# Query-key products with the one-head copies taken from the keys, images in order 2, 3, 0, 1

## The edit

ScalarE writes one-head copies of the keys instead of the queries, as it already did for the Gram products, and the same copies become the weights of the query-key products, four products of 128 columns for a group in place of one of 512. Images 2 and 3 come first, from the copies that the Gram products use, each in a wide tile of its own; the copies of images 0 and 1 then take the two tiles. The second wide inverse, which lies in the first tile, is cleared after image 0's groups. The places of W, V and T between the groups, and of the work between substitution steps, move.

```diff
-        k_head, q_head = (t[:, :].rearrange("p (c h t) -> p c h t", c=CT, h=HB) for t in wide)
+        one_head = [t[:, :].rearrange("p (c h t) -> p c h t", c=CT, h=HB) for t in wide]
+        k_head = {2: one_head[0], 3: one_head[1], 0: one_head[0], 1: one_head[1]}
...
-        FIRST_PE = {11: ("W", 0), 13: ("V", 0), 16: ("T", 0), 19: ("W", 1), 21: ("V", 1), 25: ("T", 1)}
...
-        FIRST_DVE = {43: ("w", 0), 46: ("v", 0), 51: ("w", 1), 54: ("v", 1)}
+        IN_ORDER = (2, 3, 0, 1)
+        FIRST_PE = {19: [("W", 0)], 22: [("V", 0)], 25: [("T", 0)], 29: [("W", 1)], 31: [("V", 1), ("T", 1)]}
...
+        FIRST_DVE = {42: ("w", 0), 45: ("v", 0), 50: ("w", 1), 53: ("v", 1)}
...
-            between = {3: (path.sums_out, dve, 2), 7: (path.weights, dve, 2), 8: (path.weigh, dve, 2),
-                       9: (path.kk_out, dve, 2, kk), 10: (path.sums_out, dve, 3), 14: (path.weights, dve, 3),
-                       16: (path.kk_out, dve, 3, kk), 18: (path.weigh, dve, 3)}
+            between = {3: (path.sums_out, dve, 2), 6: (path.weights, dve, 2), 7: (path.weigh, dve, 2),
+                       9: (path.kk_out, dve, 2, kk), 11: (path.sums_out, dve, 3), 13: (path.weights, dve, 3),
+                       14: (path.kk_out, dve, 3, kk), 16: (path.weigh, dve, 3)}
...
-            def q_one_head(n, c):
-                if n >= 1:
-                    sc.wait_ge(s_g, (n - 1) * GROUPS + (c + 1) * GROUPS // CT)
-                for h in range(HB):
-                    last = A(q_head[:, c, h, :], q[n][:, c, :], ACT.Copy, scale=head_sum[:, h:h + 1])
-                last.then_inc(s_qh, 1)
+            def keys_one_head(n, heads, done=None):
+                for h in heads:
+                    last = A(k_head[n][:, :, h, :], k[n], ACT.Copy, scale=head_sum[:, h:h + 1])
+                if done is not None:
+                    last.then_inc(done, 1)
...
             def clear_second():
                 sc.wait_ge(path.s_kkp, NB)
+                sc.wait_ge(s_g, 3 * GROUPS)
...
             for m in range(1, NB * GROUPS):
-                n, i = divmod(m, GROUPS)
-                qk_out(n, i)
+                qk_out(IN_ORDER[m // GROUPS], m % GROUPS)
                 if m == GROUPS - 1:
+                    y_in(2)
+                    y_in(3)
+                    keys_one_head(0, range(HB), s_again)
+                if m == 2 * GROUPS - 1:
                     y_out(0)
-                if m == GROUPS + 1:
+                    sc.wait_ge(s_g, 2 * GROUPS)
+                    keys_one_head(1, range(HB), s_again)
+                if m == 3 * GROUPS - 1:
                     clear_second()
-                if n + 1 < NB:
-                    if i == GROUPS // CT:
-                        q_one_head(n + 1, 0)
-                        if n == 0:
-                            y_in(2)
-                            y_in(3)
-                    if i == GROUPS - 1:
-                        q_one_head(n + 1, 1)
...
-                mm(bank_of(m)[:, :], k[n][:, c, half], q_head[:, c, h:h + GH, half], start=True, stop=True
-                   ).then_inc(s_g, 1)
+                for j in range(GH):
+                    last = mm(bank_of(m)[:, j * P:(j + 1) * P], k_head[n][:, c, h + j, half], q[n][:, c, half],
+                              start=True, stop=True)
+                last.then_inc(s_g, 1)
...
             path.head_sums(pe, 2, sq)
             path.turn_kv(pe, 2)
-            scores(0, 0)
-            path.gram(pe, 2, k_head)
+            path.gram(pe, 2, k_head[2])
             path.head_sums(pe, 3, sq)
+            scores(2, 0)
             path.turn_kv(pe, 3)
-            path.gram(pe, 3, k_head)
+            path.gram(pe, 3, k_head[3])
```

More of the change, by code:

```diff
@@ L1428, in delta_rule @@
         s_oroot = sem("d_o_root_ready")
-        s_qh = sem("d_q_one_head_ready")
+        s_again = sem("d_k_one_head_again")
         s_g = sem("d_qk_in_psum")
@@ L1465, in place_of @@
             return c, a, g * GH
-        FIRST_PE = {11: ("W", 0), 13: ("V", 0), 16: ("T", 0), 19: ("W", 1), 21: ("V", 1), 25: ("T", 1)}
-        FIRST_ACT = {11: ("w", 0), 13: ("v", 0), 16: ("t", 0), 19: ("w", 1), 21: ("v", 1), 25: ("t", 1)}
-        FIRST_DVE = {43: ("w", 0), 46: ("v", 0), 51: ("w", 1), 54: ("v", 1)}
+        IN_ORDER = (2, 3, 0, 1)
+        FIRST_PE = {19: [("W", 0)], 22: [("V", 0)], 25: [("T", 0)], 29: [("W", 1)], 31: [("V", 1), ("T", 1)]}
+        FIRST_ACT = {19: [("w", 0)], 22: [("v", 0)], 25: [("t", 0)], 29: [("w", 1)], 31: [("v", 1), ("t", 1)]}
+        FIRST_DVE = {42: ("w", 0), 45: ("v", 0), 50: ("w", 1), 53: ("v", 1)}
         BESIDE = ("L2 b2 y3,L3 b3 y3,y3,W20 W21,W22 W23,V20 V21 w2,V22 V23,W30 v2 W31,T2 W32,t2 W33,V30 w3 V31,V32 V33,v3 T3,t3",
@@ L1486, in delta_rule, with number @@
         REST += works(LAST)
+        def number(n, i):
+            return IN_ORDER.index(n) * GROUPS + i
         def bank_of(m):
@@ L1592, in mask @@
                 heads = mq[n][:, a, c * HB + h:c * HB + h + GH, :]
-                pool.wait_ge(s_qk, n * GROUPS + i + 1)
+                pool.wait_ge(s_qk, number(n, i) + 1)
                 TT(heads, heads, causal[:, 0:P].unsqueeze(1).to_broadcast([P, GH, P]), ALU.mult).then_inc(s_mq, 1)
@@ L1603, in _ @@
             identity(lane_y[ON_POOL], 2)
-            path.one_head_pool(pool, 2, k_head)
+            path.one_head_pool(pool, 2, k_head[2])
             nc.gpsimd.memset(inv[0][:, :, :], 0.0).then_inc(s_eye, 1)
@@ L1608, in _ @@
                 subtract(pool, nc.gpsimd, ON_POOL, i)
-            for n in range(NB):
+            for n in IN_ORDER:
                 for i in range(GROUPS):
@@ L1726, in _ @@
             A = nc.scalar.activation
-            def q_one_head(n, c):
-                if n >= 1:
-                    sc.wait_ge(s_g, (n - 1) * GROUPS + (c + 1) * GROUPS // CT)
-                for h in range(HB):
-                    last = A(q_head[:, c, h, :], q[n][:, c, :], ACT.Copy, scale=head_sum[:, h:h + 1])
-                last.then_inc(s_qh, 1)
+            def keys_one_head(n, heads, done=None):
[3 more added lines that the diff above has]
+                    last.then_inc(done, 1)
             def qk_out(n, i):
-                m = n * GROUPS + i
+                m = number(n, i)
                 c, a, h = place_of(i)
@@ L1813, in _ @@
             path.squares(sc, 2, sq)
-            path.one_head_scalar(sc, 2, k_head)
-            q_one_head(0, 0)
+            path.one_head_scalar(sc, 2, k_head[2])
+            keys_one_head(3, range(0, HB // 2))
             path.norm(sc, 2)
@@ L1818, in _ @@
             path.squares(sc, 3, sq)
-            q_one_head(0, 1)
-            qk_out(0, 0)
-            path.one_head_scalar(sc, 3, k_head)
+            keys_one_head(3, range(HB // 2, HB), path.s_kh)
+            qk_out(2, 0)
             path.norm(sc, 3)
@@ L1824, in _ @@
             for m in range(1, NB * GROUPS):
-                n, i = divmod(m, GROUPS)
-                qk_out(n, i)
+                qk_out(IN_ORDER[m // GROUPS], m % GROUPS)
                 if m == GROUPS - 1:
+                    y_in(2)
+                    y_in(3)
+                    keys_one_head(0, range(HB), s_again)
+                if m == 2 * GROUPS - 1:
                     y_out(0)
-                if m == GROUPS + 1:
+                    sc.wait_ge(s_g, 2 * GROUPS)
+                    keys_one_head(1, range(HB), s_again)
+                if m == 3 * GROUPS - 1:
                     clear_second()
-                if n + 1 < NB:
-                    if i == GROUPS // CT:
-                        q_one_head(n + 1, 0)
-                        if n == 0:
-                            y_in(2)
-                            y_in(3)
-                    if i == GROUPS - 1:
-                        q_one_head(n + 1, 1)
-                if m in FIRST_ACT:
-                    what, of = FIRST_ACT[m]
-                    DO[what](of)
+                for what, n in FIRST_ACT.get(m, ()):
+                    DO[what](n)
             for what, *of in REST:
@@ L1850, in scores @@
             def scores(n, i):
-                m = n * GROUPS + i
+                m = number(n, i)
                 c, a, h = place_of(i)
                 half = slice(a * P, (a + 1) * P)
-                if i % (GROUPS // CT) == 0:
-                    pe.wait_ge(s_qh, CT * n + c + 1)
+                if i == 0 and n < 2:
+                    pe.wait_ge(s_again, n + 1)
                 if m == ALONE + 1:
@@ L1941, in carried @@
                     pe.wait_ge(s_ob, n - 1)
-                pe.wait_ge(s_mq, (n + 1) * GROUPS)
+                pe.wait_ge(s_mq, number(n, GROUPS))
                 pe.wait_ge(s_u, (n // 2 + 1) * (CHUNKS - 1))
@@ L2015, in _ @@
             path.turn_kv(pe, 2)
-            scores(0, 0)
-            path.gram(pe, 2, k_head)
+            path.gram(pe, 2, k_head[2])
             path.head_sums(pe, 3, sq)
+            scores(2, 0)
             path.turn_kv(pe, 3)
-            path.gram(pe, 3, k_head)
+            path.gram(pe, 3, k_head[3])
```

(5 more changed lines are left out.)

## The program it belongs to

```python
def _delta_rule(q, k, v, beta):
    q = q * dk ** (-0.5)
    def step(S, inp):
        q_t, k_t, v_t, b_t = inp
        v_new = (v_t - jnp.einsum('bhd,bhdm->bhm', k_t, S)) * b_t[..., None]
        S = S + jnp.einsum('bhd,bhm->bhdm', k_t, v_new)
        o_t = jnp.einsum('bhd,bhdm->bhm', q_t, S)
        return (S, o_t)
    S, o = jax.lax.scan(step, S0, (ql, kl, vl, bl))
```

## Where the time went without the edit

| | before |
|---|---|
| median of 3 runs | 608.07 us (606.51 to 608.43) |
| profiled execution, its own time | 608.07 us |
| its span, slowest of 8 cores | 606.3 us (598.0 to 606.3) |
| PE busy | 526.2 us (87%) |
| PE weight loads | 389.3 us (64%) |
| DVE busy | 350.6 us (58%) |
| ACT busy | 215.1 us (35%) |
| POOL busy | 167.2 us (28%) |

### Its profile

One profiled execution on the slowest core, in us unless ns is written; L12 is line 12 of the kernel. 1 busy time (PEld: TensorE's weight loads), 2 busy tenths in 40 slices (PEclk: granted clock), 3 DMA queues, 4 the chain that ended last, 5 costly groups with the idle time before them and its releaser, 6 DMA issues. The chain is left out here.

```text
span 606.3 us, 9105 instructions; the slowest of 8 cores (598.0 to 606.3 us)
## 1 busy us (share of the span) xinstructions
PE 526.2 (87%) x3658; PEld 389.3 (64%) x3658; DVE 350.6 (58%) x774; ACT 215.1 (35%) x359; POOL 167.2 (28%) x195
## 2 busy tenths in 40 slices
PE   9999988989987987877777588897976999999997
PEld 7776655656655755655553154386765788888885
DVE  6253576854898277748899986464364233343422
ACT  0025324411622241243595867560022222222221
POOL 0200100308042601505278899900000120201100
PEclk9998899989999869987957678899899699999999
DMA  5602001000000000000054522003600000000000
GB/s 147 175 1 54 1 1 54 1 1 18 2 1 18 1 0 2 18 1 17 36 104 106 99 68 47 0 2 89 191 1 2 18 18 18 17 18 1 5 15 17
DMA packets 43835, 21.00 MB, mean 35 GB/s; under 512 B 30591, under 2 KB 42385, under 8 KB 43793
## 3 DMA queue, kind: packets, MB, share of 16 engines
q1 hardware_dynamic: 43572, 20.36, 13.1%
q10 hardware_dynamic: 221, 0.06, 0.1%
HBM read 15.17 MB, written 5.24 MB: 34 GB/s over the span
## 5 line engine op out<-in xcount | busy, mean ns | idle before, releaser
L2280 PE MATMUL m_pH<-lanes_then_lead_in,head_then_expert_weights 128*128 128x256 f32 x256 | 62.9, 390 | 0.0
L54 POOL TENSOR_TENSOR idle_pool<-idle_pool 1x1 f32<-1x1 f32 x14 | 4.8, 342 | 204.5 <-DVE ln_mv L784 202.9
L2289 PE MATMUL m_pY<-head_then_expert_weights,m_hid 128*128 128x256 f32 x256 | 60.3, 379 | 0.0
L2184 DVE SCALAR_TENSOR_TENSOR m_acc<-m_pY,m_gate,m_acc 128x256 f32<-128x256 f32 x56 | 24.5, 480 | 59.7 <-PE m_pY L2289 59.7
L2225 ACT ACTIVATE m_hid<-m_pH,m_bi 128x256 f32<-128x256 f32 x64 | 26.8, 470 | 82.9 <-PE m_pH L2280 82.9
L2280 PEld LDWEIGHTS m_pH<-lanes_then_lead_in,head_then_expert_weights 128*128 128x128 f32 x256 | 48.8, 195 | 7.7 <-issue 1.3
L2289 PEld LDWEIGHTS m_pY<-head_then_expert_weights,m_hid 128*128 128x128 f32 x256 | 48.4, 190 | 6.5
L818 DVE TENSOR_TENSOR att<-p_ab,causal 128x768 f32<-128x768 f32 x32 | 30.5, 952 | 31.3 <-PE p_ab L1200 31.1
L1594 POOL TENSOR_TENSOR d_qk_causal<-d_qk_causal,causal 128x512 f32<-128x512 f32 x32 | 39.3, 1261 | 0.0
L1200 PE MATMUL p_ab<-feats 64*128 64x256 f32 (+1 forms) x256 | 31.1, 363 | 7.1 <-DVE att L818 7.1
L1200 PEld LDWEIGHTS p_ab<-feats 64*128 64x128 f32 x256 | 23.1, 195 | 18.9 <-DVE att L818 9.4
(11 more groups left out here) (290 smaller groups left out, 1073.8 us busy)
## 6 DMA issues: line engine op xcount, KB each, us to landing
head_then_expert_weights<-in_w_in SPq DMA_DIRECT2D x1, 2048.0 KB, 12.2
head_then_expert_weights<-in_w_dn SPq DMA_DIRECT2D x1, 2048.0 KB, 17.7
xin<-in_x SPq DMA_DIRECT2D x12, 132.0 KB
xin<-in_x SPq DMA_DIRECT2D x24, 65.0 KB
scr_lanes_k<-d_kk_of_chunks SPq DMA_DIRECT2D x3, 512.0 KB, 3.6
scr_h<-h SPq DMA_DIRECT2D x4, 256.0 KB, 2.2
lanes_then_lead_in<-scr_lanes_k SPq DMA_DIRECT2D x8, 128.0 KB, 3.9
d_squares<-scr_lanes_k SPq DMA_DIRECT2D x8, 128.0 KB, 3.7
```

Of the source, the lines that this page charges most:

```text
L2184: last = nc.vector.scalar_tensor_tensor(acc[:, t, :], pY[e % 2][:, t, :], gate[parity][:, t, e:e + 1], (acc if e else h3[parity])[:, t, :] ...
L2280: last = mm(pH[e % 2][:, f, :], wi[:, e, c, f * P:(f + 1) * P], xT[parity][:, c, :], start=(c == 0), stop=(c == CT - 1))
L2289: last = mm(pY[e % 2][:, t, :], hid[:, e % 2, c, t * P:(t + 1) * P], wd[:, e, c, :], start=(c == 0), stop=(c == CT - 1))
```

## Measured

Change in run time: +0.55%.

The changed kernel is slower: 612.54 us median (608.87 to 640.38, 17 runs) beside 608.07 us (606.47 to 632.55, 17 runs), a ratio of 1.0055 with a 95% interval of 1.0034 to 1.0076. Forecast were 603.7 us and a range of 599 to 609. The profiled execution took 610.9 us, its slowest core 609.1.

What follows compares the result with a forecast made beforehand. The prediction took the scan's start to be bound by the loop of products and evictions: 8.4 us of VectorE's wait returned, less 4 us of new waits in the substitution, about 4.4 us faster, 603.7 us, range 599 to 609.

Steps and rivals of the forecast that it cites:

- ScalarE's loop of products and evictions gets shorter by 10 us or more: Query-key loop before the scan: 19.7 us of query copies go, 10 us of key copies come, start some 3 us sooner.
- a group stays as dear on TensorE: Query-key groups on TensorE: still 512 columns, about the 1.05 us of before, with more weight loads beside them.
- The whole 8.41 us of VectorE's wait before the scan are returned: Scan's start: the loop ends 10 us or more sooner, so VectorE's 8.41 us wait for TensorE's first update goes.
- VectorE's waits inside the substitution grow by 4 us: Before the scan: late move of image 0's inverse, late clearing, and W 0 and W 1 met earlier cost about 4 us.
- Behind the scan's start the whole stage shifts rigidly: From the scan's start on: the whole stage moves with that start; no size of its own was given.
- The way named for a slower outcome: Inverses late, image 0's by 6 us, image 1's as much again; substitution ends beyond 394 us, about 611 us; slower 0.16.

## Looking back

### Why the prediction was wrong

The main cause of the measured outcome is TensorE's clock in the scan behind the changed loop. There the same instructions took 61.4 us in place of 58.3 (means of eight cores), because the granted clock fell at the first of two gaps of 1.44 and 1.51 us in which TensorE sits idle between the scan's halves. Before the change it had held there on all eight cores; after, it fell there on seven, and on five of them it stayed at its lower level for the next 13.7 us. With products whose result nobody reads in both gaps, the changed kernel took the time of the kernel before (ratio 0.9998, 0.9965 to 1.0032, after 1.0055, 1.0034 to 1.0076); with the same products in the kernel before nothing was gained (1.003, 0.9985 to 1.0074). That no gain stood against this loss is the doing of VectorE's waits ahead of the scan, which grew by 8.2 us where 4 were forecast.

Point by point:

- *ScalarE's loop of products and evictions gets shorter by 10 us or more, and a group stays as dear on TensorE.* Right. Measured from the first substitution step on the slowest core of each profile, the last group was evicted 11 us sooner (382.3 less 312.8 beside 390.5 less 310.3). A group in eight instructions of 128 columns with eight weight loads took 1.06 us where two of 512 columns had taken 1.05.
- *The whole 8.41 us of VectorE's wait before the scan are returned.* The wait is gone: VectorE went from its last substitution step straight into the first state product. But that is not 8.41 us sooner by itself: TensorE's first update, which now stood behind image 1's turned v and not behind the last group, started only 6.1 us sooner (387.08 less 312.8 beside 390.67 less 310.3).
- *VectorE's waits inside the substitution grow by 4 us.* This step failed. They grew by 8.2 us in the median of the cores (3.0 to 11.2), and ate the gain. Most of the growth is at W of image 0, the product on TensorE that applies that image's inverse, for which VectorE had waited 0.7 us at most and now waited 5.4 to 5.8; at W of image 1 it went from 1.4 to 3.6 us to 5.4 to 6.1. The forecast named the late clearing and the late move of image 0's inverse, but its size was read from the slowest core alone: there, as on one other, the waits had been about 6 us, and the growth was indeed 5 us; on the other six they had been 2.2 to 3.6. So the time from the first substitution step to the first state product, 82.4 and 82.2 us on two cores and 77.0 to 79.3 on six, became 78.8 to 79.8 on all, and the mean stood still (79.6 and 79.4). With seven eighths of the clearing left out, it fell to 76.3 to 76.9 us on four of six cores, which shows what the clearing's length costs, some 3 of the 8 us. For W of image 0 the cause is read from the timelines and not shown by a run: on seven cores W didn't wait for its inverse, but stood behind query-key products that had been idle while ScalarE wrote the second 5.00 us block of key copies (5.06 us on the slowest core). The forecast named only the block ahead of the inverse's move.
- *Behind the scan's start the whole stage shifts rigidly.* This step failed, and it decided the sign: no term stood in the sum for TensorE's clock in the scan, and the scan took 3.1 us longer in the mean (62.6 to 63.0 us on five cores, where six had taken 57.8 or 57.9). The way named for a slower outcome, inverses so late that the substitution ends beyond 394 us, did not come about: it ended at 392.6 us on a core that had begun 2.5 us later.

What stays open: why the clock held through the first gap before and not after. The changed kernel has an earlier stretch at half clock at the end of the loop of products and evictions (0.58 over 10 us), but the fall doesn't follow from it: with idle products there that stretch went altogether on three cores, and the clock fell at the first gap all the same (scan 60.0 us); on the others such a stretch came right behind the scan's start instead (scan 63.9 to 66.9 us, ratio 1.0115). The Trainium skill, "TensorE: Matmul & The Clock Gate", Part 1, says that the monitor behind the clock runs free of the kernel, so that one kernel's changes of level come at different points from run to run. The trace agrees as far as cores can stand for runs: one of the eight kept its clock through the first gap after the change, and its scan took 57.5 us. But seven fell there and none before the change, which a free phase alone doesn't explain, and no run here sets that phase by itself.

### What to carry to other kernels

Work that was taken off one engine's path came back here as another's wait; read that wait on all cores, not only on the slowest, for a gain on two of eight moves only them. A stretch that "only shifts" can still change: where TensorE's gaps of 1 to 2 us sit close together, compare its granted clock there before and after, and the length of one instruction on both sides. To tell such a loss from a real wait, put idle products into the gaps of both kernels. As a remedy they have to be measured at their place: in the scan's gaps they took the loss away, at the loop's end they made the kernel slower (ratio 1.0115).

### What was not expected of the hardware

Over all profiles the scan's length could nearly be told from its mean granted clock: 56 us at 1.00, 57 to 58 at .97, 60 at .91, 62.6 at .86, 63.9 at .83 and 66.9 at .78, core by core. TensorE also stayed at the lower level while its records show it busy throughout (10.00 of 10 us over 419 to 429 us on core 2 of the changed kernel, clock 0.53), with products on 32 of 128 rows or columns for the most part; before that it had been idle in the two gaps. And four times the weight loads of a query-key group cost nothing beside its products: 0.9 us from one group's start to the next, as before. The Trainium skill, "TensorE: Matmul & The Clock Gate", section "Architectural detail: the array is 16× 32×32, not 1× 128×128", says that the queue may pull weight loads ahead of products in flight; the trace agrees, with 25 us more of weight loads and 1.6 us more of busy products.
